# Joining GpSimd's pair sums with an accumulating transfer in a cross-attention kernel

### Which function is being tuned?

```python
# x (4,1024,512), ctx (4,2048,512); 16 heads of 32; weights 512x512
def layer1(x, ctx, mask):                       # cross-attention with residual
    h = layernorm(x)
    q, k, v = heads(h @ Wq.T + bq), heads(ctx @ Wk.T + bk), heads(ctx @ Wv.T + bv)
    s = einsum('bhqd,bhkd->bhqk', q, k) / sqrt(32)
    p = softmax(where(mask == 0, -inf, s), -1)
    return x + merge(einsum('bhqk,bhkd->bhqd', p, v)) @ Wo.T + bo
def layer2(x):                                  # three products, no activation between them
    return x + tanh(layernorm(x) @ W @ W1 @ W2 + bias)
out = layer2(layer1(x, ctx, mask))
```

### What was edited?

For head groups 0 and 1, whose two pair sums went into `sums[:, 0]` and `sums[:, 1]` with a product group for each, GpSimd now issues a transfer that adds `sums[:, 1]` onto the other sum (`sums[:, 0]` for group 0, a new tile `sums_other` for group 1), and TensorE does one product group with the joined tile. Head groups 2 and 3 keep their product groups. Fourth and sixth pair sums wait for the transfers, the fifth and seventh for product groups. The order string and the places of the tasks that hang on it are changed as well; it has two d fewer.

```diff
+        sums_other = at("sums_other", [P, 4, NQ], F32, r_xT)
...
-        ATTENTION = ("sntsnsnsnsnnsww" "nsnsnnsnsnwdw" "nnssnnsnwt" "nssndw" "nnssnw" "nssnnw" "nsnnsnsnd"
-                     "tssww" "dssww" "ssdd" "wssw" "ssw" "dddw")
+        ATTENTION = ("stnsnsnsnsnnswn" "snsnnsnsnwwnsns" "nnstwnsnsnwnsnn" "snsnwnsnsnwnssn" "ndwtsswwdsswssw" "dssdwwssddwdw")
...
-                     "d": [("den", p, 0) for p in range(PAIRS)] + [("den_unit", u, 0) for u in range(2 * PAIRS, UNITS)]}
+                     "d": [("den", p, 0) for p in (1, 3, 4, 5, 6)] + [("den_unit", u, 0) for u in range(2 * PAIRS, UNITS)]}
...
-        TAKE = {("nat", 3, 4): 0}
-        SPREAD = {("nat", 3, 7): 0}
-        NORMALISE = {("nat", 3, 8): 0}
-        COPY_ACC = {(4, 1): 0, (9, 0): 1, (12, 1): 2}
+        TAKE = {("nat", 3, 15): 0}
+        SPREAD = {("maxT", 3, 0): 0}
+        NORMALISE = {("maxT", 3, 0): 0}
+        COPY_ACC = {(6, 0): 0, (10, 1): 1, (13, 1): 2}
         HIGH_WO = {(2, 1): 0, (3, 1): 1, (4, 1): 2, (5, 1): 3}
-        HIGH_A = {(10, 1): 0, (13, 1): 1, (15, 1): 2}
+        HIGH_A = {(11, 1): 0, (14, 0): 1, (15, 1): 2}
...
+                elif what == "den" and k == 0 and n < 4:
+                    pe.wait_ge(joined, 16 * (n // 2 + 1))
+                    denominators(k, n // 2, sums[:, 0] if n == 1 else sums_other, True, True, 2)
...
-                if what == "den" and n == 0:
+                if what == "den" and n == 1:
                     pe.wait_ge(wf_h, 4)
...
+            def add_units(pair, out_):
+                pool.wait_ge(exp_done, 4 * pair + 4)
+                G.tensor_tensor(out_, prob[:, 2 * pair % 4, :, :], prob[:, 2 * pair % 4 + 1, :, :], ALU.add).then_inc(sum_done, 1)
+
+            def join(hg, to):
+                pool.wait_ge(sum_done, 2 * hg + 2)
+                G.dma_start(to, sums[:, 1], accum_op=ALU.add).then_inc(joined, 16)
+
             for pair in range(PAIRS):
-                add_pair(0, pair)
+                if pair == 2:
+                    for m in range(HG):
+                        pool.wait_ge(k_stacked[m], STACKED)
+                    add_units(2, sums_other)
+                elif pair in (0, 1):
+                    add_units(pair, sums[:, pair])
+                elif pair in (3, 5):
+                    pool.wait_ge(joined, 16 * (pair // 2))
+                    add_units(pair, sums[:, 1])
+                else:
+                    pool.wait_ge(den_ps, 2 if pair == 4 else 5)
+                    add_units(pair, sums[:, 0])
+                if pair == 1:
+                    join(0, sums[:, 0])
+                if pair == 3:
+                    join(1, sums_other[:, :, :])
```

More of the change, by code:

```diff
@@ L164, in build @@
         normed, a_h, a_l, a_l_last = sems("normed a_h a_l a_l_last")
-        inverted, spread_done = sems("inverted spread_done")
+        inverted, spread_done, joined = sems("inverted spread_done joined")
         more_w, dif_ready, alpha_exp, alpha_ps, more_free, more_normed, more_a_h, more_a_l, more_chain = sems(
@@ L203, in build @@
         DENS = PAIRS + 2
-        TAKE = {("nat", 3, 4): 0}
-        SPREAD = {("nat", 3, 7): 0}
-        NORMALISE = {("nat", 3, 8): 0}
-        COPY_ACC = {(4, 1): 0, (9, 0): 1, (12, 1): 2}
+        TAKE = {("nat", 3, 15): 0}
+        SPREAD = {("maxT", 3, 0): 0}
+        NORMALISE = {("maxT", 3, 0): 0}
+        COPY_ACC = {(6, 0): 0, (10, 1): 1, (13, 1): 2}
         HIGH_WO = {(2, 1): 0, (3, 1): 1, (4, 1): 2, (5, 1): 3}
-        HIGH_A = {(10, 1): 0, (13, 1): 1, (15, 1): 2}
+        HIGH_A = {(11, 1): 0, (14, 0): 1, (15, 1): 2}
         ORDER = unit_order()
-        assert [n for what, n, _ in ORDER if what == "den"] == list(range(PAIRS))
         def more_order():
@@ L409, in weigh, with denominators @@
                 ins.then_inc(pv_done, 1)
-            def denominators(k, hg, tile, first, last):
+            def denominators(k, hg, tile, first, last, pairs=1):
                 if first and k == 0 and hg:
@@ L417, in denominators @@
                     ins = M.matmul(ps[g * DK:(g + 1) * DK, 7, :], ones32[:, :], tile[:, g, :], start=first, stop=last)
-                ins.then_inc(den_ps, 1)
+                ins.then_inc(den_ps, pairs)
             def step(k, what, n, p):
```

### What does the profiler show before the change?

One profiled execution on the slowest core, in us unless ns is written; L12 is line 12 of the kernel. 1 busy time (PEld: TensorE's weight loads), 2 busy tenths in 40 slices (PEclk: granted clock), 3 DMA queues, 4 the chain that ended last, 5 costly groups with the idle time before them and its releaser, 6 DMA issues.

```text
span 155.6 us, 2046 instructions; the slowest of 8 cores (154.3 to 155.6 us)
## 1 busy us (share of the span) xinstructions
PE 148.8 (96%) x732; PEld 100.8 (65%) x732; DVE 100.3 (64%) x213; ACT 79.0 (51%) x117; POOL 88.4 (57%) x60
## 2 busy tenths in 40 slices
PE   7899999999999999999999999999998999999990
PEld 5567887888887887888654544444332338888890
DVE  0478869483328787878774937898153338499953
ACT  3352457973630711132397968588777944021241
POOL 2068349993480660034988998795999940000080
PEclk9999999999999999999999999999999999999999
DMA  4999892378999999955051000000000003000025
GB/s 126 272 271 354 212 336 94 95 149 244 244 226 276 223 227 232 236 122 244 0 225 53 0 0 1 3 4 0 8 0 0 0 4 72 6 0 4 0 87 183
DMA packets 7440, 18.80 MB, mean 121 GB/s; under 512 B 1138, under 2 KB 1922, under 8 KB 6658
## 3 DMA queue, kind: packets, MB, share of 16 engines
q1 hardware_dynamic: 7074, 17.57, 42.7%
q0 software_dynamic: 320, 1.05, 1.9%
q10 hardware_dynamic: 32, 0.01, 0.1%
HBM read 11.09 MB, written 1.05 MB: 78 GB/s over the span
## 4 chain that ended last, share of the span: by engine, by line
PE 79%; DMA 7%; POOL 5%; DVE 4%; ACT 1%; issue 1%; SPq 1%; POOLq 0%
PE ps L378 10%; PE ps L442 8%; PE ps L407 7%; PE ps L505 7%; PE ps L397 7%; PE ps L544 7%; PE ps L535 7%; POOL sums L828 5%; PE ps L367 5%; PE ps L369 5%; PE ps L368 5%; PE ps L417 4%; DMA ks<-kst_lo 4%; DMA mask_sb<-in_mask 3%; DVE m_run L956 2%; PE ps L362 2%
## 5 line engine op out<-in xcount | busy, mean ns | idle before, releaser
L956 DVE TENSOR_REDUCE m_run<-ps 128x1 f32<-128x512 f32 x64 | 43.6, 690 | 12.3 <-PE ps L378 11.3
L677 ACT ACTIVATE prob<-ps 128x1024 f32<-128x1024 f32 x32 | 31.1, 1024 | 8.6 <-PE ps L397 6.7
L828 POOL TENSOR_TENSOR sums<-prob 128x2048 f32<-128x2048 f32 x7 | 32.1, 4593 | 4.5 <-ACT prob L677 4.5
L378 PE MATMUL ps<-ks,qs 97*128 97x512 f32 x64 | 25.8, 413 | 0.5 <-DVE m_run L956 0.2
L397 PE MATMUL ps<-qs,ks 99*128 99x512 f32 x64 | 19.8, 412 | 0.4 <-DVE m_run L956 0.3
L378 PEld LDWEIGHTS ps<-ks,qs 97*128 97x128 f32 x64 | 11.9, 188 | 9.5 <-DVE m_run L956 4.2
L407 PE MATMUL ps<-prob,vals 128*32 128x512 f32 x128 | 16.3, 599 | 0.0
L397 PEld LDWEIGHTS ps<-qs,ks 99*128 99x128 f32 x64 | 11.1, 189 | 7.1 <-ACT prob L677 3.0
L883 POOL TENSOR_TENSOR y_out<-y_out,x 128x512 f32<-128x512 f32 x3 | 3.9, 1294 | 20.7 <-ACT y_out L789 20.7
L811 POOL TENSOR_TENSOR wf_lo<-wf_raw,wf_hi 128x512 fp32r<-128x512 f32 x4 | 5.1, 1290 | 12.2 <-ACT wf_hi L649 12.2
L983 DVE STREAM_TRANSPOSE den<-ps 128x512 f32<-128x512 f32 x4 | 2.9, 717 | 12.7 <-PE ps L417 12.7
(11 more groups left out here) (140 smaller groups left out, 330.2 us busy)
## 6 DMA issues: line engine op xcount, KB each, us to landing
pair_raw<-in_w SPq DMA_DIRECT2D x4, 512.0 KB, 6.9
qs<-qst_hi SPq DMA_DIRECT2D x8, 256.0 KB, 11.0
ks<-kst_hi SPq DMA_DIRECT2D x8, 256.0 KB, 11.0
x_sb<-in_x SPq DMA_DIRECT2D x1, 1024.0 KB, 11.0
wq_raw<-in_wq SPq DMA_DIRECT2D x2, 512.0 KB
wk_raw<-in_wk SPq DMA_DIRECT2D x1, 1024.0 KB, 18.1
qs<-qst_lo SPq DMA_DIRECT2D x4, 256.0 KB, 10.9
wv_raw<-in_wv SPq DMA_DIRECT2D x1, 1024.0 KB, 9.4
```

What stands on the lines that cost most here:

```text
L378: M.matmul(ps[:, nat_bank(turn), :], qs[0:MASK_ROW + 1, h, qt * P:(qt + 1) * P], ks[0:MASK_ROW + 1, h, :], start=True, stop=True).then_inc ...
L677: A.activation(prob[:, u % 4, 2 * half:2 * half + 2, :], ps[:, 2 * half:2 * half + 2, :], ACT.Exp, scale=SCALE).then_inc(exp_done, 1)
L828: G.tensor_tensor(sums[:, pair % 2, :, :], prob[:, u % 4, :, :], prob[:, u % 4 + 1, :, :], ALU.add).then_inc(sum_done, 1)
L956: V.tensor_reduce(dst, ps[:, nat_bank(turn), :], AX, ALU.max).then_inc(nat_done, 1)
```

### What were the times without the change?

| | before |
|---|---|
| median of 3 runs | 157.86 us |
| profiled execution, its time | 157.41 us |
| profiled execution, span of its slowest core | 155.6 us |
| TensorE matmul busy (PE) | 148.8 us, 96% |
| GpSimd busy (POOL) | 88.4 us, 57% |
| VectorE busy (DVE) | 100.3 us, 64% |
| ScalarE busy (ACT) | 79.0 us, 51% |
| seven pair sums of GpSimd (L828) | 32.1 us, mean 4593 ns |
| share of PE in the chain that ended last | 79% |
| share of POOL in that chain | 5% |

### Faster or slower?

Change in run time: +2.1%.

| | before | after |
|---|---|---|
| median of 4 runs | 157.88 us | 161.59 us |
| ratio of the times, 95% interval | | 1.0214, 1.0143 to 1.0284 |
| spans of the eight cores in the profiled execution | 154.3 to 155.6 us | 156.0 to 160.1 us |

The change made the kernel slower by 2.1%, and the interval lies wholly above 1%. All ratios, and the medians from here on, leave out runs over 1.5% above the fastest of their kernel or with one die longer at a lower clock: the kernel after then has 161.22 us (160.80 to 161.97), the kernel before still 157.88 us. The ratios are taken from the single runs, so they can differ a little from the quotient of two medians.

The account below looks back on a forecast made before the run. TensorE and GpSimd were taken to share attention's limit. The last pair sum's end moved by -2.8 (idle) + 3 (stalls) + 2 (issues) = +2.2 us; moved scores gave back 1.8, leaving +0.4: 158.2 us, range 155.7 to 162.0.

Parts of the forecast that it names:

- The removed products: TensorE in attention: two denominator product groups fewer, about 1 us each, so 2.1 us removed.
- The limit by GpSimd: End of attention: GpSimd keeps all seven pair sums, and TensorE can close its last denominators only after the last one.
- idle time of GpSimd: GpSimd before 109 us, waiting for exponentials (0.94 and 1.82 us): earlier scores win back up to 2.8 us.
- the sum for the end of GpSimd: End of the last pair sum: -2.8 idle won back, +3 stalls, +2 issues, giving +2.2 us.
- The issues: GpSimd issuing the two transfers: 1 us each, 2 us in all.
- The landing: Accumulating transfer, reading two tiles for each written: 8 to 9 us, against 4.8 to 5.7 us for a plain 1 MB load.
- The stalls of GpSimd: GpSimd waiting for the transfers: about 2.5 us at the sixth sum, perhaps 0.5 us at the fourth, 3 us together.
- The step that failed: Scores moved ahead of other work: taken to give back 1.8 us more, turning +2.2 into +0.4 us.
- The faster case: Transfer lands within 6 us, nothing stalls, GpSimd idle time and removed products both won: 155.6 us; faster by over 1%, 0.29.
- The slow case: Transfer needs 11 us, each join stalls GpSimd by some 4 us: about 162 us; slower by over 1%, 0.36.

### Why was the prediction right in range and wrong in size?

The prediction was 158.2 us, with 155.7 to 162.0 us as range and slower by over 1% as the likeliest of the three cases, at 0.36 against 0.35 for no change. The time is 161.59 us, the median of all four runs, 3.4 us above the central figure and near the top of the range; the median that goes with the ratio, and that is used below, is 161.22 us. That the range holds is in part luck, since most of the cost came by paths that the prediction did not have.

**The main cause, outright.** The two accumulating transfers cost 5.7 us: the changed kernel takes 161.22 us, and the same kernel with both transfers left out 155.49 us. They cost it on TensorE, in waits and in the lowered clock that followed them. What the change took away was worth 2.3 us against the kernel before (157.76 - 155.49), and the transfers cost more than that.

**The removed products.** I said that two product groups less save 2.1 us of TensorE. Right: without the transfers the stretch of attention is 48.3 us instead of 50.5.

**The limit by GpSimd.** I said that GpSimd's seven sums and two issues would set the end, so that the saved products reach the end only through idle time of GpSimd. The idle time was there to win back: without the transfers its last sum ended at 121.3 us on core 1, not 123.9. But with the transfers GpSimd did not set the end: on the slowest core its last sum waited 2.83 us for a product group of TensorE, which stood still for 4.45 us before it, and ended at 127.7 us. So the sum for the end of GpSimd followed the wrong path.

**The issues.** I put them at 1 us each, after a piece of 0.78 us called issue in the chain of waits. That reading was wrong: the word stands there for time in which an engine waits for nothing that the profile shows, and no transfer was issued in that piece. The size was right by luck: 0.97 and 0.87 us in the rows.

**The landing.** I estimated 8 to 9 us for an accumulating transfer of 1 MB. Measured 6.9 to 9.3 us over the cores and runs, so the size held.

**The stalls of GpSimd.** I put 2.5 us before the sixth sum and 0.5 us before the fourth. Measured 2.43 us and none on core 7; on the other cores the sixth sum waited 0.44 us (core 4) or not at all. Right in size for the slowest core.

**The step that failed** is the one after that sum: "Scores are also moved ahead of other work, which I take to give back 1.8 us more, so +0.4 us." No row gave this term, and without the transfers the whole gain in attention was the 2.1 us of the removed products, so moved scores gave back nothing. With them the opposite happened. I had charged each transfer to GpSimd alone, which waits to reuse a buffer, and not to TensorE, which wants the data. TensorE works in one order, so one denominator group that waits holds up the scores and weighings behind it. On core 7 GpSimd issued the second transfer at 105.3 us, TensorE came to its denominator group at 110.0 us, and the transfer landed at 114.4: 4.45 us of idle TensorE. With the second transfer alone left in, the kernel took 161.89 us.

**Two mechanisms were left out altogether.** First, the transfers delayed others: the low parts of the row maxima, 8 KB, landed 5.7 to 6.3 us after their issue behind the first transfer on seven cores instead of 1.8 us before, and TensorE idled 1.1 to 1.8 us there. The next such rows landed 3.8 to 4.8 us after their issue behind the second transfer on six cores, with 0.6 to 0.8 us more of idle TensorE. With the first transfer alone left in, the kernel took 158.95 us; with it issued 0.8 us later, behind the rows, the first of these waits vanished. Second, the clock: after a wait the granted clock fell from 1.00 to 0.50 for 3.4 or 6.8 us on seven of eight cores, where the kernel before kept 1.00. Cores of one execution with the same wait of about 3.5 us at the second transfer had 51.9 us of attention with the clock kept, 53.2 to 53.3 with 3.4 us of half clock and 54.2 to 54.5 with 6.8 us.

**Why the parts do not add.** Against 155.49 us with neither, the first transfer alone costs 3.5 us and the second alone 6.4 us, but both together 5.7 us, not 9.9. The second transfer's issue hangs on GpSimd, which the first wait of TensorE does not delay: counted from the first score product it was issued at 28.2 us both in the changed kernel (28.6 us on core 7) and in the kernel that issues the first transfer behind the rows. On the seven cores with the first wait two things then made the second one short. TensorE came later, at 34.7 to 37.0 us instead of 32.6 to 32.7. And the transfer landed sooner, at 35.2 to 36.0 us instead of 36.8 to 37.4, as it took 7.0 to 7.8 us instead of 8.7 to 9.2. So they waited 0 to 1.3 us there instead of 4.2 to 4.8. This is how the kernel without the first wait came to be the slower one, 162.71 us.

**The other sides.** The faster case that I named, 155.6 us if nothing stalls, is what the kernel without the transfers did, at 155.49 us; with them it could not come, as each needed at least 6.9 us. The slow case, a transfer of 11 us with stalls of 4 us at each and about 162 us, does not follow from my own terms: 157.86 - 2.8 + 8 + 2 - 1.8 gives 163.3 us. The time came near 162 us without either: the transfers took up to 9.1 us, and GpSimd stalled 2.43 us at most.

### What carries over to other kernels?

Charge a transfer to the engine that needs its data, at the moment when it wants them, and not only to the engine that issues it or reuses the buffer: here 1 MB of accumulation needed 6.9 to 9.3 us, and on the slowest core the consumer was 4.7 us away (110.0 - 105.3). Look for the small transfers in flight at the same time that a matrix engine waits for, since 8 KB issued 0.85 us behind 1 MB took 6.3 us instead of 1.8. And count an idle stretch of TensorE with the clock behind it, which here added 1.3 to 2.6 us to a wait of 3.5 us; when two waits lie in a row, removing the first may only lengthen the second.

### What did the runs show of the hardware that was not expected?

- The clock does not follow the length of the wait. With the second transfer alone, core 6 idled 3.58 us and kept clock 1.00, while core 0 idled 3.57 us and ran at 0.50 for 6.8 us. In the changed kernel a wait of 1.13 us was enough on core 1, and 1.75 us was not on core 4. What picks the cores was not found.
- The same accumulating transfer of 1 MB, the second one, took 7.0 to 7.8 us on seven cores of the changed kernel and 9.1 us on the eighth, 9.2 to 9.3 us on all cores with the first one left out, and 8.7 to 9.2 us with the first one issued behind the rows. So it is not the first one's absence that makes it long. The times go with when the next row maxima were issued: 2.0 to 3.3 us behind the transfer wherever it took 8.7 to 9.3 us, 4.0 to 5.1 us behind it where it took 7.6 to 7.8, and 6.6 us behind it where it took 7.0. Whether those rows cause it stays open; no run isolates it from other work of the cores at that time.
- Of two 8 KB transfers behind one of 1 MB, the one issued 0.3 us behind it took 1.7 to 1.9 us and the one issued 0.8 to 0.9 us behind it 5.7 to 6.3 us, on seven cores; issued 0.44 us behind it, on the eighth, the second one took 3.6 us.
- The issue of such a transfer holds GpSimd for 0.87 to 0.98 us, and the sum next to it reads 4.93 us instead of 4.60.
